# Statistics of two x tiles ahead of the copies, a new order of the first groups, and K before Q in head 0

## The chip, the cores and the metric

The kernel runs on the 8 cores of one Trainium2 chip. Each core has a matrix engine (TensorE, PE in the profile), a vector engine (VectorE, DVE), an activation engine (ScalarE, ACT), a general engine (GpSimd, POOL), which here only issues DMAs, and a sync engine (SyncE, SP), which issues DMAs too. Cores 0 to 3 are one die and cores 4 to 7 the other. The metric is the device time of the slowest core in microseconds.

## The reference

The input x is 4 sequences of 2048 tokens with 4096 features. One layer is computed: an attention block behind a layer norm, then a linear layer with LoRA terms behind a second layer norm, each with a residual.

```python
x = x + attn(layernorm(x), wq, wk, wv, wo)
x = x + ffn(layernorm(x), gate, kernel, bias, lora_A, lora_B, lora_A_shared, lora_B_shared)

# attn: 8 KV heads of 128; q has 4 groups of heads that share K and V
q = x @ wq; k = x @ wk; v = x @ wv
scores = softmax(einsum('bghqd,bhdk->bhqk', q, k) / sqrt(128))
values = einsum('bhqk,bhkd->bhqd', scores, v)
return values @ wo

# ffn
base_out = x @ kernel + bias
A_eff = gate @ lora_A; B_eff = gate @ lora_B      # of one sequence
return base_out + (x A_eff^T) B_eff^T + (x A_shared^T) B_shared^T
```

The einsum of the scores sums over the 4 groups of q, so the kernel adds the four slices of wq of a head first.

## The kernel before

**Division.** A core takes one half (1024 tokens) of one sequence, its own tokens, and computes K and V of the other half too. A tile is 128 tokens. Tiles 0 to 7 are the other half (`x_oth`), tiles 8 to 15 the core's own (`x_own`). A chunk is 512 tokens, so four tiles; `xc[0]` and `xc[1]` hold the normalised, transposed tiles 0 to 3 and 4 to 7, `xc[2]` and `xc[3]` the own ones.

**A tile's way.** SP loads it (2 MB, f32) into one of four buffers `xb` (line 257). VectorE takes its statistics (`bn1`, line 510, eight instructions and two small ones). ScalarE takes a square root (315), VectorE makes scale and bias (`ln_scale`, 501 and 503), ScalarE writes the normalised tile `xtm` in bf16 (`norm1`, 319). TensorE transposes it in 4 parts of 8 blocks into the four banks of `psS` (`ln_t`, 668). VectorE copies parts 0 and 1 into `xc` (519), ScalarE parts 2 and 3 (329); both are called `evac_lt1`. A part of the next tile is transposed only when the same part of the tile before has been copied. In what follows T4 is the transposes of tile 4.

**Groups.** A group is 32 matmuls of 128x512 (6.9 us at full clock) that project one chunk with one weight slice of 128 columns (`proj`, 674). Groups 0 to 31 are K and V of the other half: 16 slices (even ones of wk, odd ones of wv) times 2 chunks. `oth_group(sl, c)` gives a group's number; before, slices 0 to 3 are first taken for chunk 0 (groups 0 to 3), then for chunk 1 (groups 4 to 7). A group of chunk 0 needs T0 to T3 copied, one of chunk 1 T4 to T7. `T_AFTER` says behind which group which tile is transposed. From group 32 on each head has 6 groups, K, Q and V of both own chunks; they are cut in quarters between the score, softmax and value work of the attention. In head 0 the order is K0, V0, Q0, K1, V1, Q1 (`FIRST_HEAD`), the figure being the chunk.

**Weights.** POOL loads slices with a cast from f32 to bf16 into the ring (line 883); slice n of the first 16 goes into slot n % 4. The slot's last user must be done first. Q's slice is the sum of four loads in two halves each (line 899 the first, 901 the three that add), each half waiting for the one before on its semaphore.

**Early order of transfers.** Tiles 0 to 3 are loaded at once; slices 0 and 1 follow when tile 3 has landed. Tile 4 is issued when slice 0 has landed, tile 5 when slice 1 has landed, tile 6 when tile 4 has landed, tile 7 when tile 5 has landed, tile 8 when tile 7 has landed. Slices 2 and 3 are issued when tiles 4 and 5 have landed.

Each engine runs its program in the written order and waits on semaphores, so an instruction that waits holds all behind it on its engine.

Of the kernel before, what the change touches and what calls it, by code (L numbers as in the profile page):

```python
# [22 lines left out]
KiB = 1024  # L23


FIRST_HEAD = [("K", 0), ("V", 0), ("Q", 0), ("K", 1), ("V", 1), ("Q", 1)]
OTHER_HEADS = [("K", 0), ("K", 1), ("Q", 0), ("V", 0), ("V", 1), ("Q", 1)]

LAG = 5
# [11 lines left out]
def oth_group(sl, c):  # L41

    if sl < 4:
        return 4 * c + sl
    if sl < 14:
        return 8 + 2 * (sl - 4) + c
    return 28 + 2 * c + (sl - 14)
# [2 lines left out]

OTH = sorted(((sl, c) for sl in range(16) for c in range(2)), key=lambda a: oth_group(*a))
V_OTH = [gi for gi, (sl, c) in enumerate(OTH) if sl % 2]
T_AFTER = {1: (4,), 2: (5,), 3: (6, 7), 9: (8,), 11: (9,), 13: (10,), 15: (11,), 29: (12,), 30: (13,), 31: (14,)}

LN2T_AFTER = {4: 0, 5: 1, 7: 2, 9: 3, 11: 4, 13: 5, 15: 6}

# [28 lines left out]
def build_nc():  # L85
# [75 lines left out]
    def x_buf(t):  # L161
        return t % 4 if t < 8 else t % 2
# [29 lines left out]
    with contextlib.ExitStack() as stx:  # L192
# [4 lines left out]
        d_x = [sem(f"d_x{i}") for i in range(4)]  # L197
# [45 lines left out]
        def sync_prog(e):  # L243
            e.dma_start(out=idn[:, :], in_=ident).then_inc(d_idn, 16)
            e.dma_start(out=gate_b[:, :], in_=gate_bi).then_inc(d_gate, 16)

            for t in range(16):
                src = x_oth if t < 8 else x_own
                if t >= 4:
                    e.wait_ge(a_norm, t - 3 if t < 10 else t - 1)  # L250
                if t in (4, 5):
                    e.wait_ge(d_ring[t - 4], 16)
                if t in (6, 7):
                    e.wait_ge(d_x[t - 6], 32)
                if t == 8:
                    e.wait_ge(d_x[3], 32)
                e.dma_start(out=xb[x_buf(t)][:, :], in_=src[(t % 8) * 128:(t % 8 + 1) * 128, :]).then_inc(d_x[x_buf(t)], 16)

            e.wait_ge(t_grp, 32)
            for k in range(33):  # L260
                if k >= 2:
                    e.wait_ge(v_lora, k - 1)
                src = lat[k] if k < 16 else lbt[k - 16] if k < 32 else last
                e.dma_start(out=lraw[k % 2][:, :], in_=src).then_inc(d_lraw[k % 2], 16)
            e.wait_ge(v_lout, 2)
            e.dma_start(out=s_tmpb.rearrange("r (a c) -> (r a) c", a=4), in_=lout[:, :]).then_inc(d_tmp, 16)

            def load_xr(qt):
                e.dma_start(out=xr[qt][:, :], in_=x_own[qt * 128:(qt + 1) * 128, :]).then_inc(d_xr[qt], 16)

            def store_xnew(qt):
                e.wait_ge(v_wo, 8 * qt + 8)
                e.dma_start(out=s_xnew[qt * 128:(qt + 1) * 128, :], in_=xr[qt][:, :]).then_inc(d_xnew[qt], 16)

            e.wait_ge(t_grp, own_group(7, "V", 0) + 1)
            load_xr(0)
            load_xr(1)
            for qt in (0, 1):
                store_xnew(qt)
                e.wait_ge(a_norm, 17 + qt)  # L280
                e.wait_ge(d_xnew[qt], 16)
                load_xr(qt + 2)
            e.wait_ge(t_pt, 128)
            e.wait_ge(t_o, 32)
            load_xr(4)
            load_xr(5)
            store_xnew(2)
            store_xnew(3)
            for qt in (4, 5):
                store_xnew(qt)  # L290
                e.wait_ge(a_norm, 17 + qt)
                e.wait_ge(d_xnew[qt], 16)
                load_xr(qt + 2)
            store_xnew(6)
            e.wait_ge(a_norm, 23)
            e.wait_ge(d_xnew[6], 16)
            e.wait_ge(d_tmp, 16)
            e.dma_start(out=B_cat[0:32, :], in_=s_tmpb).then_inc(d_bcat[0], 16)
            store_xnew(7)
            e.wait_ge(a_norm, 24)  # L300
            e.wait_ge(d_xnew[7], 16)
            e.dma_start(out=bias_sb[:, :], in_=bias_b).then_inc(d_bias, 16)

            for idx in range(64):
                nb, t = divmod(idx, 8)
                e.wait_ge(v_out, idx + 1)
                e.dma_start(out=out[t * 128:(t + 1) * 128, nb * 512:(nb + 1) * 512],
                            in_=res[idx % 8][:, :]).then_inc(d_out[idx % 8], 16)
            for i in range(8):
                e.wait_ge(d_out[i], 128)  # L310

        def scalar_prog(e):
# [8 lines left out]
            def norm1(t):  # L321
                sqrt_norm(t, xb[x_buf(t)][:, :], xtm_buf(t)[:, :])

            def evac_lt1(t):
                for g in (2, 3):
                    e.wait_ge(t_lt, 4 * t + g + 1)
                    if t == 12:
                        e.wait_ge(t_grp, 30)
                    e.activation(ln_dst(t)[:, g * 8:(g + 1) * 8, :], psL3(g), AF.Copy).then_inc(a_lt, 1)
# [24 lines left out]
            evac_lt1(2)  # L354
            evac_lt1(3)
            for gi in range(32):
                if gi in (2, 3):
                    norm1(gi + 3)
                evac_oth(gi)
                if gi >= 1 and gi - 1 in V_OTH:  # L360
                    evac_vt_oth(gi - 1)
                if gi == 0:
                    norm1(4)
                elif gi in (1, 2):
                    evac_lt1(gi + 3)
                elif gi == 3:
                    evac_lt1(6)
                    norm1(7)
                    evac_lt1(7)
                    norm1(8)  # L370
                elif gi == 6:
                    norm1(9)
                elif gi in (9, 11, 13):
                    evac_lt1(T_AFTER[gi][0])
                    norm1(T_AFTER[gi][0] + 2)
                elif gi == 15:
                    evac_lt1(11)
                elif gi in (29, 30, 31):
                    norm1(gi - 16)
                    evac_lt1(gi - 17)  # L380
# [30 lines left out]
            for g in range(64):  # L411
                h, r = divmod(g, 8)
                n = g - LAG
# [40 lines left out]
            for k in range(16):  # L454
                n = 59 + k
# [34 lines left out]
        def vector_prog(e):  # L490
# [29 lines left out]

            bn1(0)
            ln_scale(0)
            for t in range(1, 16):
                if 4 <= t <= 8:
                    evac_lt1(t - 1)
                if 10 <= t <= 13:
                    evac_lt1(t - 2)
                if t != 14:
                    bn1(t)
                if t == 13:  # L530
                    bn1(14)
                ln_scale(t)
                if t <= 3:
                    evac_lt1(t - 1)
                if t >= 13:
                    evac_lt1(t - 1)
            evac_lt1(15)

            def max_s(n):
# [35 lines left out]
            for g in range(64):  # L575
                n = g - LAG
# [31 lines left out]
            for k in range(16):  # L608
                n = 59 + k
# [268 lines left out]
        def gpsimd_prog(e):  # L878
# [24 lines left out]
            for n in range(16):  # L903
                if n == 0:
                    e.wait_ge(d_x[3], 16)
                if n in (2, 3):
                    e.wait_ge(d_x[n - 2], 32)
                load_slice(n, (wv if n % 2 else wk)[n // 2])
            load_slice(slice_of(0, "K"), wk[0])
            add_wq(0, 0)  # L910
# [117 lines left out]
```

## Time and profile before

| | |
|---|---|
| median of 3 runs | 1465.62 us (1465.3 to 1683.95) |
| profiled execution | 1464.15 us |
| its span on the slowest core (core 4) | 1462.6 us |
| spans of the 8 cores | 1451.6 to 1462.6 us |
| PE busy | 1384.0 us, 95% |
| DVE, ACT, POOL busy | 606.0, 369.8, 90.4 us |
| moved by DMA | 231.28 MB, mean 158 GB/s |

All times count from the span's start on core 4 unless another core is named. The page's second section shows where TensorE is not busy: of 40 slices of 36.6 us the first four read 1, 6, 6 and 8 tenths, and nearly all others 9. The granted clock reads 9, 8, 7 in the first three slices and 9 (90% or more) in all others.

In a row of the timeline the first number is the start, the second the length in us up to the last end of the run of instructions that is shown merged, and in brackets stands how long the engine was idle before and what ended that.

### The profile page before, as it was taken

Reading aid. Unit: us, or ns where it says so; the run is one execution under the profiler, and the core shown is the slowest. Engines: PE = TensorE matmul, PEld = TensorE weight load, DVE = VectorE, ACT = ScalarE, POOL = GpSimd, SP = SyncE. Lnnn points to the kernel's source line nnn. Section 1 sums busy time; section 2 is a strip of 40 time slices with the busy share of each in tenths; the row PEclk is TensorE's granted clock in tenths of the full one; section 3 lists DMA queues with packets and bytes.
Section 4 is the critical chain, followed back from the end, with each engine's and each line's share of the span. In section 5 each row is a group of like instructions: output and inputs, shape, how many; then the busy total and the mean of one; then the engine's idle time right before and its main releaser. Section 6 shows DMA issues by size and latency. Waiting matters only on the chain.

```text
span 1462.6 us, 20625 instructions; the slowest of 8 cores (1451.6 to 1462.6 us)
## 1 busy us (share of the span) xinstructions
PE 1384.0 (95%) x7936; PEld 700.8 (48%) x7936; DVE 606.0 (41%) x867; ACT 369.8 (25%) x385; POOL 90.4 (6%) x141
## 2 busy tenths in 40 slices
PE   1668999998999999999999999999999999999999
PEld 1434554453455555555555545554444444444443
DVE  5543350021567766765555696741211111111111
ACT  3544341142333333333333346541000000000000
POOL 0000000011110111101110000010000000000000
PEclk9879999999999999999999999999999999999999
DMA  8975984489999998989985546899978476495410
GB/s 242 223 226 108 218 192 72 74 147 148 138 180 172 178 163 157 175 153 140 149 116 86 145 172 176 314 239 210 203 190 151 123 173 131 129 177 111 130 58 37
DMA packets 48142, 231.28 MB, mean 158 GB/s; under 512 B 5616, under 2 KB 5616, under 8 KB 34544
## 3 DMA queue, kind: packets, MB, share of 16 engines
q0 software_dynamic: 19632, 109.32, 49.8%
q1 hardware_dynamic: 19200, 103.86, 20.7%
q10 hardware_dynamic: 9216, 16.78, 4.1%
q8 instruction: 67, 1.10, 0.3%
q14 instruction: 27, 0.22, 0.1%
HBM read 305.44 MB, written 33.82 MB: 232 GB/s over the span
## 4 chain that ended last, share of the span: by engine, by line
PE 85%; DMA 10%; DVE 2%; issue 1%; ACT 1%; SPq 0%; POOL 0%; DVEq 0%; ACTq 0%; POOLq 0%
PE psP L674 35%; PE psS L836 15%; PE psP L836 7%; PE psP L809 5%; PE psT L750 4%; PE psS L737 4%; PE psO L762 3%; PE psO L836 3%; PE psT L836 3%; DMA xb<-x_oth 3%; DMA kerb<-ker 2%; DMA ring<-wq 2%; DMA ring<-wk 2%; PE psS L668 2%; PE psS L858 1%
## 5 line engine op out<-in xcount | busy, mean ns | idle before, releaser
L674 PE MATMUL psP<-xc,ring 128*128 128x512 bf16 x2560 | 592.4, 382 | 16.2 <-DMA ring<-wk 8.0
L674 PEld LDWEIGHTS psP<-xc,ring 128*128 128x128 bf16 x2560 | 246.2, 99 | 292.2 <-issue 27.5
L836 PE MATMUL psS<-kerb,xn2c 128*128 128x512 bf16 x1024 | 226.6, 379 | 0.0
L541 DVE TENSOR_REDUCE asm<-psS 128x1 f32<-128x2048 f32 x64 | 146.5, 2289 | 98.9 <-PE psS L737 98.7
L408 ACT ACTIVATE P<-psS,asm 128x2048 bf16<-128x2048 f32 x64 | 125.9, 1968 | 169.8 <-DVE asm L541 148.4
L836 PEld LDWEIGHTS psS<-kerb,xn2c 128*128 128x128 bf16 x1024 | 97.6, 98 | 120.7 <-issue 7.5
L547 DVE COPY PT<-psT 128x1024 bf16<-128x1024 bf16 x128 | 88.4, 690 | 87.9 <-PE psT L750 87.9
L809 PE MATMUL psP<-wos,O_fm 128*128 128x512 bf16 x512 | 114.4, 379 | 0.6 <-DVE xr L595 0.6
L836 PE MATMUL psP<-kerb,xn2c 128*128 128x512 bf16 x512 | 113.6, 379 | 1.4 <-DMA kerb<-ker 1.4
L651 DVE TENSOR_TENSOR res<-res,psS 128x512 f32<-128x512 f32 x32 | 22.0, 687 | 172.0 <-PE psS L842 172.0
L668 PE MATMUL psS<-idn,xtm 128*128 128x128 bf16 x512 | 40.4, 251 | 50.9 <-ACT xtm L319 50.7
L510 DVE BATCH_NORM_STATS2 stats<-xb 128x6 f32<-128x512 f32 x128 | 77.4, 678 | 26.0 <-DMA xb<-x_oth 20.3
L750 PEld LDWEIGHTS psT<-idn,P 128*128 128x128 bf16 x1024 | 67.2, 98 | 32.5 <-issue 5.8
L750 PE MATMUL psT<-idn,P 128*128 128x128 bf16 x1024 | 78.0, 219 | 3.1 <-DVE PT L547 3.1
L836 PEld LDWEIGHTS psP<-kerb,xn2c 128*128 128x128 bf16 x512 | 48.8, 98 | 61.5 <-issue 5.0
L809 PEld LDWEIGHTS psP<-wos,O_fm 128*128 128x128 bf16 x512 | 49.3, 98 | 57.0 <-issue 1.7
L643 DVE TENSOR_TENSOR res<-res,bias_sb 128x512 f32<-128x512 f32 x64 | 43.7, 685 | 55.0 <-DMA bias_sb<-bias_b 36.0
L319 ACT ACTIVATE xtm<-xb,stats 128x4096 bf16<-128x4096 f32 x16 | 60.8, 3801 | 12.4 <-DVE stats L503 9.8
L668 PEld LDWEIGHTS psS<-idn,xtm 128*128 128x128 bf16 x512 | 37.9, 115 | 54.0 <-issue 53.1
L901 POOL DMA_DIRECT2D ring<-wq x48 | 41.7, 876 | 265.3 <-DMA ring<-wq 255.6
L836 PE MATMUL psO<-kerb,xn2c 128*128 128x512 bf16 x256 | 57.1, 379 | 0.0
L836 PE MATMUL psT<-kerb,xn2c 128*128 128x512 bf16 x256 | 57.1, 379 | 0.0
(81 smaller groups left out, 868.5 us busy)
## 6 DMA issues: line engine op xcount, KB each, us to landing
ring<-wq POOLq DMA_DIRECT2D x64, 512.0 KB, 9.2
kerb<-ker POOLq DMA_DIRECT2D x32, 1024.0 KB, 23.5
xb<-x_oth SPq DMA_DIRECT2D x8, 2048.0 KB, 19.7
ring<-wk POOLq DMA_DIRECT2D x16, 1024.0 KB, 11.7
ring<-wv POOLq DMA_DIRECT2D x16, 1024.0 KB, 14.8
xb<-x_own SPq DMA_DIRECT2D x8, 2048.0 KB, 11.0
xr<-x_own SPq DMA_DIRECT2D x8, 2048.0 KB, 10.3
s_xnew<-xr SPq DMA_DIRECT2D x8, 2048.0 KB, 9.2
```

Of the source, the lines that this page charges most:

```text
L319: e.activation(dst, src, AF.Identity, scale=st(t, 4), bias=st(t, 5)).then_inc(a_norm, 1)
L408: e.activation(P[n % 2][:, :], psS[:, :], AF.Exp, bias=nmx[n % 2], accum_out=sexp[n % 2]).then_inc(a_exp, 1)
L510: op = e.bn_stats(st(t, 16 + 6 * k, 6), xb[x_buf(t)][:, k * 512:(k + 1) * 512])
L541: e.tensor_reduce(nmx[n % 2], psS[:, :], AX.X, ALU.max, negate=True).then_inc(v_max, 1)
L547: e.tensor_copy(PT3[:, half * 8:(half + 1) * 8, (m % 2) * 128:(m % 2 + 1) * 128], psT3).then_inc(v_pt, 1)
L668: op = e.transpose(psL[:, g * 1024 + k * 128:g * 1024 + (k + 1) * 128], src[:, kc * 128:(kc + 1) * 128], idn[:, :])
L674: op = e.matmul(psP[gid % 2], w[:, kc * 128:(kc + 1) * 128], x[:, kc * CH:(kc + 1) * CH], start=(kc == 0), stop=(kc == NKC - 1))
L737: op = e.matmul(psS[:, c * 512:(c + 1) * 512], q, kk[:, (c % 2) * CH:(c % 2 + 1) * CH], start=True, stop=True)
L750: op = e.transpose(psTb[:, k * 128:(k + 1) * 128], P[m % 2][:, blk * 128:(blk + 1) * 128], idn[:, :])
L762: op = e.matmul(psO[:, 0:256], v[:, (blk % 8) * 128:(blk % 8 + 1) * 128], PT3[:, blk, :], start=(blk == 0), stop=(blk == 15))
L809: op = e.matmul(psP[w % 2], O_fm[:, hh * TOWN + qt * 128:hh * TOWN + (qt + 1) * 128], wos[cb][:, hh * 512:(hh + 1) * 512], start=(hh == 0) ...
L836: op = e.matmul(cbank[t], xt[:, kc * CH + (t % 4) * 128:kc * CH + (t % 4 + 1) * 128], kerb[j % 9][:, k * 512:(k + 1) * 512], start=(kc == ...
```

## The change

Four orders change, and no instruction is added or removed.

- Groups 0 to 7: slices 0, 1 and 2 for chunk 0, then 0 and 1 for chunk 1, then 3 for chunk 0, then 2 and 3 for chunk 1. T4 and T5 both follow group 1, T6 and T7 both follow group 2.
- VectorE takes the statistics of tiles 4 and 5, then copies T4 and T5, then does the same with tiles 6 and 7. ScalarE normalises tile 5 before it copies T4, and tile 7 before it copies T6.
- Transfers: tile 6 waits for tile 5 (not 4), tile 7 follows tile 6 without a wait, and slice 3 waits for tile 7 (not 5). Tile 8 still waits for tile 7.
- Head 0: K0, V0, K1, Q0, V1, Q1.

```diff
-FIRST_HEAD = [("K", 0), ("V", 0), ("Q", 0), ("K", 1), ("V", 1), ("Q", 1)]
+FIRST_HEAD = [("K", 0), ("V", 0), ("K", 1), ("Q", 0), ("V", 1), ("Q", 1)]
+
+FIRST_OTH = [(0, 0), (1, 0), (2, 0), (0, 1), (1, 1), (3, 0), (2, 1), (3, 1)]
...
     if sl < 4:
-        return 4 * c + sl
+        return FIRST_OTH.index((sl, c))
...
-T_AFTER = {1: (4,), 2: (5,), 3: (6, 7), 9: (8,), 11: (9,), 13: (10,), 15: (11,), 29: (12,), 30: (13,), 31: (14,)}
+T_AFTER = {1: (4, 5), 2: (6, 7), 9: (8,), 11: (9,), 13: (10,), 15: (11,), 29: (12,), 30: (13,), 31: (14,)}
@@ sync_prog
-                if t in (6, 7):
-                    e.wait_ge(d_x[t - 6], 32)
+                if t == 6:
+                    e.wait_ge(d_x[1], 32)
@@ scalar_prog
             for gi in range(32):
-                if gi in (2, 3):
-                    norm1(gi + 3)
+                if gi == 2:
+                    norm1(6)
                 evac_oth(gi)
                 if gi >= 1 and gi - 1 in V_OTH:
                     evac_vt_oth(gi - 1)
                 if gi == 0:
                     norm1(4)
-                elif gi in (1, 2):
-                    evac_lt1(gi + 3)
-                elif gi == 3:
+                elif gi == 1:
+                    norm1(5)
+                    evac_lt1(4)
+                    evac_lt1(5)
+                elif gi == 2:
+                    norm1(7)
                     evac_lt1(6)
-                    norm1(7)
                     evac_lt1(7)
                     norm1(8)
@@ vector_prog
             bn1(0)
             ln_scale(0)
-            for t in range(1, 16):
-                if 4 <= t <= 8:
+            for t in (1, 2, 3):
+                bn1(t)
+                ln_scale(t)
+                evac_lt1(t - 1)
+            evac_lt1(3)
+            for t in (4, 6):
+                bn1(t)
+                ln_scale(t)
+                bn1(t + 1)
+                ln_scale(t + 1)
+                evac_lt1(t)
+                evac_lt1(t + 1)
+            for t in range(8, 13):
+                bn1(t)
+                ln_scale(t)
+                if t >= 9:
                     evac_lt1(t - 1)
-                if 10 <= t <= 13:
-                    evac_lt1(t - 2)
...
@@ gpsimd_prog
-                if n in (2, 3):
-                    e.wait_ge(d_x[n - 2], 32)
+                if n == 2:
+                    e.wait_ge(d_x[0], 32)
+                if n == 3:
+                    e.wait_ge(d_x[3], 32)
```

The first place is TensorE between the first two groups and the first groups of chunk 1. In the names `xc_43` is chunk 0 and `xc_44` chunk 1, `ring_69` to `ring_72` are slots 0 to 3. Before:

```order
L674 MATMUL psP<-xc_43,ring_70 128x512 x32
L668 MATMUL psS<-idn,xtm_63 128x128 x32
L674 MATMUL psP<-xc_43,ring_71 128x512 x32
L696 MATMUL psT<-idn,vf_94 128x128 x4
L668 MATMUL psS<-idn,xtm_64 128x128 x32
L674 MATMUL psP<-xc_43,ring_72 128x512 x32
L668 MATMUL psS<-idn,xtm_63 128x128 x32
L668 MATMUL psS<-idn,xtm_64 128x128 x32
L674 MATMUL psP<-xc_44,ring_69 128x512 x32
```

And in the change (where the lines 668, 674 and 696 are 683, 689 and 711):

```order
L689 MATMUL psP<-xc_43,ring_70 128x512 x32
L683 MATMUL psS<-idn,xtm_63 128x128 x32
L683 MATMUL psS<-idn,xtm_64 128x128 x32
L689 MATMUL psP<-xc_43,ring_71 128x512 x32
L711 MATMUL psT<-idn,vf_94 128x128 x4
L683 MATMUL psS<-idn,xtm_63 128x128 x32
L683 MATMUL psS<-idn,xtm_64 128x128 x32
L689 MATMUL psP<-xc_44,ring_69 128x512 x32
L689 MATMUL psP<-xc_44,ring_70 128x512 x32
L689 MATMUL psP<-xc_43,ring_72 128x512 x32
```

T5 has moved ahead of slice 2's group, and slice 3's group (`ring_72`) has moved from the place before T6 to behind two groups of chunk 1.

The second place is VectorE from the small instructions of tile 4 to the statistics of tile 6 (`xb_59` to `xb_62` are the four buffers of tiles 4 to 7). Before:

```order
L501 RECIPROCAL stats<-stats 128x1
L503 TENSOR_SCALAR stats<-stats 128x1
L519 COPY xc_44<-psS 128x8x128 x2
L510 BN_STATS stats<-xb_60 128x6 x8
L494 BN_AGGR stats<-stats 128x2
L496 TENSOR_SCALAR stats<-stats 128x1
L501 RECIPROCAL stats<-stats 128x1
L503 TENSOR_SCALAR stats<-stats 128x1
L519 COPY xc_44<-psS 128x8x128 x2
L510 BN_STATS stats<-xb_61 128x6 x8
```

And in the change, from the statistics of tile 5 on:

```order
L514 BN_STATS stats<-xb_60 128x6 x8
L498 BN_AGGR stats<-stats 128x2
L500 TENSOR_SCALAR stats<-stats 128x1
L505 RECIPROCAL stats<-stats 128x1
L507 TENSOR_SCALAR stats<-stats 128x1
L523 COPY xc_44<-psS 128x8x128 x4
L514 BN_STATS stats<-xb_61 128x6 x8
```

The copies of T4 now stand behind the statistics of tile 5, in one piece with those of T5; the statistics of tile 6 stand behind both, and those of tile 7 ahead of the copies of T6.

The third place is TensorE at the start of head 0 (`xc_45` and `xc_46` are the own chunks, `ring_69` K's slice, `ring_71` V's, `ring_70` Q's). Before, and then in the change:

```order
L674 MATMUL psP<-xc_45,ring_71 128x512 x32
L674 MATMUL psP<-xc_45,ring_70 128x512 x32
L674 MATMUL psP<-xc_46,ring_69 128x512 x32
L737 MATMUL psS<-koth_74,qown 128x512 x2
```

```order
L689 MATMUL psP<-xc_45,ring_71 128x512 x32
L689 MATMUL psP<-xc_46,ring_69 128x512 x32
L689 MATMUL psP<-xc_45,ring_70 128x512 x32
L752 MATMUL psS<-koth_74,qown 128x512 x2
```

K's group of the second own chunk has changed places with Q's group of the first.

## Rows read from the trace of the kernel before

**Rows 1.** Spans and granted clock of two cores (all cores view).
```profile
core 4: 1462.6 us, clock 0.983
core 5: 1461.1 us, clock 0.981
```

**Rows 2.** PE by stretch: stretch, its length, PE busy, clock, DMA share, GB/s.
```profile
0.00:117.54 117.54, 57.43 (x388) 0.83 0.79 215
117.54:344.64 227.10, 225.34 (x1276) 1.00 0.74 142
344.64:366.66 22.02, 16.77 (x65) 0.84 0.88 130
366.66:1462.60 1095.94, 1084.48 (x6209) 1.00 0.74 156
```

**Rows 3.** Timeline of PE, 67 to 125 us.
```profile
67.08 1.95 PE L668 MATMUL psS<-idn,xtm 128*128 128x128 bf16 x32
77.03 9.77 PE L674 MATMUL psP<-xc,ring 128*128 128x512 bf16 x32 [8.00 <-DMA ring<-wk]
89.02 7.07 PE L674 MATMUL psP<-xc,ring 128*128 128x512 bf16 x32 [0.22 <-DVE xc L519]
99.43 3.46 PE L668 MATMUL psS<-idn,xtm 128*128 128x128 bf16 x32 [3.34 <-ACT xtm L319]
112.54 3.57 PE L668 MATMUL psS<-idn,xtm 128*128 128x128 bf16 x32 [9.65 <-ACT xtm L319]
117.54 7.07 PE L674 MATMUL psP<-xc,ring 128*128 128x512 bf16 x32 [1.43 <-ACT xc L329]
```

**Rows 4.** Timeline of DVE and ACT, 69 to 107 us.
```profile
69.00 4.83 DVE L510 BATCH_NORM_STATS2 stats<-xb 128x6 f32<-128x512 f32 x8
75.24 0.21 DVE L503 TENSOR_SCALAR stats<-stats 128x1 f32<-128x1 f32 x1
87.57 1.29 DVE L519 COPY xc<-psS 128x1024 bf16<-128x1024 bf16 x2 [12.12 <-PE psS L668]
88.78 4.83 DVE L510 BATCH_NORM_STATS2 stats<-xb 128x6 f32<-128x512 f32 x8
95.38 3.80 ACT L319 ACTIVATE xtm<-xb,stats 128x4096 bf16<-128x4096 f32 x1 [0.74 <-DVE stats L503]
101.89 4.83 DVE L510 BATCH_NORM_STATS2 stats<-xb 128x6 f32<-128x512 f32 x8
```

**Rows 5.** Issues by line: tile 7; then tiles 8 and 9 and the landing of these two.
```profile
L257 SPq DMA_DIRECT2D xb<-x_oth x1: 327/327/327, 67.6 to 67.6; - x1
L257 SPq DMA_DIRECT2D xb<-x_own x2: 328/350/372, 89.6 to 90.1; - x2
DMA to landing us min/median/max: 9.7/13.2/16.7
```

**Rows 6.** Issue of slice 3 (timeline of POOL) and its time to landing.
```profile
68.03 0.53 POOL L883 DMA_DIRECT2D ring<-wv  x1 [10.73 <-DMA xb<-x_oth]
DMA to landing us min/median/max: 20.5/20.5/20.5
```

**Rows 7.** DMA queue of SP from 67.6 to 76.6: packets, MB, share of 16 engines.
```profile
q1 hardware_dynamic: 100, 1.59, 50.4%
```

**Rows 8.** Chain of waits, 317 to 350 us.
```profile
317.65 22.89 DMA ring<-wq
341.06 8.49 DMA ring<-wq
```

**Rows 9.** Timeline of PE, 337 to 367 us.
```profile
337.58 7.07 PE L674 MATMUL psP<-xc,ring 128*128 128x512 bf16 x32
349.89 16.77 PE L674 MATMUL psP<-xc,ring 128*128 128x512 bf16 x64 [5.25 <-DMA ring<-wq]
```

**Rows 10.** Core 5: timeline of PE around the first group of chunk 1, then head 0.
```profile
116.35 7.84 PE L674 MATMUL psP<-xc,ring 128*128 128x512 bf16 x29 [1.43 <-ACT xc L329]
350.00 16.33 PE L674 MATMUL psP<-xc,ring 128*128 128x512 bf16 x64 [4.66 <-DMA ring<-wq]
```

More of the change, by code:

```diff
@@ L522, in vector_prog @@
             ln_scale(0)
-            for t in range(1, 16):
-                if 4 <= t <= 8:
-                    evac_lt1(t - 1)
-                if 10 <= t <= 13:
-                    evac_lt1(t - 2)
[L528 to L531, printed above, removed]
+            for t in (1, 2, 3):
[14 more added lines that the diff above has]
+                if t >= 9:
+                    evac_lt1(t - 1)
+            bn1(13)
+            bn1(14)
+            for t in (13, 14):
                 ln_scale(t)
[L533 to L536, printed above, removed]
+                evac_lt1(t - 1)
+            bn1(15)
+            ln_scale(15)
+            evac_lt1(14)
             evac_lt1(15)
```

## The prediction

> **What bounds the kernel now.** I read the cores first: the time is that of core 4, and core 5 is 1.5 us behind it, so both have to gain [rows 1]. Then the busy time by stretch: from 366.66 us to the end PE is busy 1084.5 of 1095.9 us at full clock, and from 117.54 to 344.64 it is busy 225.3 of 227.1 us. Only two stretches have slack: the first 117.54 us, with 57.4 us busy and clock 0.83, and the 22.0 us from 344.64 on, with clock 0.84 [rows 2]. The change touches both. What PE saves there moves all that follows forward, since the later loads wait for PE's own progress.
>
> In the first stretch the timeline of PE gives a chain [rows 3]. T4 starts at 67.08, slice 2's group waits until 77.03 for its weights, T5 can only follow that group (about 86.9), T6 waits for ScalarE until 99.43, T7 until 112.54 (9.65 us idle), and the first group of chunk 1 starts at 117.54. VectorE tells why T6 and T7 are late: after tile 5's statistics it waits 12.12 us for T5, because the copies of T5 stand ahead of tile 6's statistics, which so begin at 88.78; tile 7's begin at 101.89, though the tile landed at 89.6 (tile 8 waits for it and is issued then) [rows 4, 5]. In the second stretch Q's first group waits 5.25 us for the last half of the weight sum, which the chain of waits follows back to the half that landed at about 340.5 [rows 8, 9].
>
> **Part 1: the opening.** Durations: from the start of a tile's statistics to the start of its normalisation 6.6 us (88.78 to 95.38), normalisation 3.80; VectorE is free again 6.45 us after the start (69.00 to 75.24 + 0.21) [rows 4]. T starts 0.25 us after the normalisation ends (99.18 to 99.43). The next tile's statistics start 2.46 us after T starts (99.43 to 101.89), and from T7's start to the group of chunk 1 it is 5.0 us (112.54 to 117.54) [rows 3, 4].
>
> Tile 5 lands at 67.6 in both (its place in the queue and its neighbours stay; tile 7's issue, which waited for it, shows the time) [rows 5]. In the change nothing stands ahead of its statistics: normalisation 74.2 to 78.0, T5 at 78.25. T5 takes about 3.5 us at the low clock, as T6 and T7 do now, so it ends at 81.8; ScalarE's copies of T4, now behind tile 5's normalisation, are 1.94 us of work and overlap that. Slice 2, there since 77.0, is then 4.8 us early. I price its group as now, 9.77 us, to 91.5. Statistics of tile 6 from 80.7, normalisation 87.3 to 91.1, T6 at 91.8 behind the group and V's four transposes. Tile 7's statistics can start at 87.2, its normalisation at 93.8, T7 at 97.85, the group of chunk 1 at 102.9. It lasts 6.9 us, so it ends at 109.8. That is four groups done, as many as there are now at 117.54: **7.7 us** saved.
>
> Two costs are not in the trace. The first is when tile 7 lands. Tiles 6 and 7 are issued together at 67.6. Tiles 8 and 9, two alone, took 9.7 and 16.7 us to land [rows 5], which gives 84.3 for tile 7. Slice 2 is in flight until about 77, and SP's queue had 50.4% of the engines in those 9 us [rows 7]: up to 4.5 us more, 88.8. The other end is tile 7's present 22.0 us from the same 67.6 with slice 3 beside it, plus the 2.7 us (9.7 less 7.0) of a start that is no longer hidden: 92.3. I take 87.5, nearest to the pair alone with half a slice beside it; that is 0.3 us behind what VectorE allows, and the saving is 7.4. With 92.3 the group of chunk 1 starts at 108.0 and 2.7 are saved. The ends are 2.7 and 7.7. The 2.7 us of start are the row's case for issuing early: tile 6 was queued behind tile 5 before and isn't now. The Trainium skill's page "DMA: Bandwidth & Descriptors", "Rules for kernel authors", says the same (issue early and wait late, so that the fixed setup cost overlaps) and so speaks against this wait; by its roughly 2 us of fixed cost instead of 2.7 tile 7 would land 0.7 us sooner.
>
> The second is PE's clock. PE is idle from 69 to 78 before T5, and after a wait of 8.00 us slice 2's group took 9.77 us against 7.07 [rows 3]. If all of it ran at the low level (1.2 GHz), by the ratio of T7's 3.57 to T4's 1.95 it would take 12.9 us and end at 94.7. ScalarE has to empty it, and V's transposes (1.2 us), before tile 7's square root; the group of chunk 1 would start at about 106, and 4.6 would be saved. With no low clock nothing is gained, since normalisation of tile 6 is the later one. The Trainium skill, "TensorE: Matmul & The Clock Gate", Part 1, says that the throttled clock is the default and activity releases it, with a cold matmul of 512 columns at 426.7 ns; the trace agrees as to the slow start, and by that figure a wholly cold group would be 13.7 us and the saving 3.8.
>
> I take **7.0** for the opening, 0.4 under the chain for ScalarE's queue, where two more evacuations now stand ahead of tile 7.
>
> Moved past on the queues: POOL's slice 3 is issued at 87.5, not 68.03. It is wanted by the third group from 103.2, so at 117.0; 29.5 us against 20.5 that it took [rows 6]. POOL's next issue waits for group 3 anyway. Tile 8, issued at 87.6, shares with slice 3: between 9.7 alone and 22.0 (tile 7, beside a slice and behind a tile) I take 16 us, so 103.6. Its normalisation then ends at 114.0 and stands ahead of group 3's evacuation, which the group at 117.0 needs: 2.4 us to spare. The new order of groups 3 to 7 costs nothing in itself: the slots of slices 0 to 3 are free after groups 3, 4, 6 and 7, where it was 4, 5, 6 and 7.
>
> **Part 2: K before Q.** V's group ends its 32 matmuls at 344.5 (6.9 us for 32 from 337.58); Q starts at 349.89, after 5.25 us of wait, and the 64 matmuls from there take 16.77 us [rows 9] where twice 6.9 and the tail of 0.17 are 13.97: 2.8 us go to the low clock after the wait. In the change K1 runs in the gap, from 344.6 to 351.5, and Q's last half, landed at 349.55 [rows 8], is 1.6 us early. K's weights have long been there and T15 is copied while V runs. The scores wait for a group that has just ended in either order. Saved: 5.25 + 2.8 = **8.05**. All loads of Q's sum are released by groups or by one another, so they move forward with part 1. The other end is that Q's last half doesn't move with PE's 7.0: then PE waits 7.0 - 1.6 = 5.4 us and nothing of part 2 is kept but the place of the wait.
>
> **Sum.** 7.0 + 8.05 = 15.0: core 4 ends at 1447.6. Core 5 has the same two waits, 116.35 and 350.00, with 4.66 + (16.33 - 13.97) = 7.0 in the second [rows 10]; with 7.0 in the first it ends at 1447.1, so core 4 stays the slowest. The execution was 1464.15 for a span of 1462.6, so 1449.1; the median of the runs is 1.5 us above it: **1450.6**.
>
> **Rivals.**
> - *Opening held up*: tile 7 at 92.3, or the slow group. Against it: the DMA engines are full only while a slice is beside the tiles, and slice 3 is gone from there. 2.7 to 4.6 saved there, total about 11.5: 1454. Chance 0.18.
> - *Q's wait comes back*: the halves are slowed by other loads now that PE asks sooner; one took 22.89 us [rows 8], and only 1.6 us are spare. Total 7 to 10: 1457. Chance 0.10.
> - *Slower*: tile 8 shares with slice 3 and lands late; ScalarE's program has its normalisation ahead of group 3's evacuation, and PE stops at the group after next. PE waits for every us by which tile 8 lands after 106.0; it turns the change into a loss from 121 on (15 us later), 33 us after issue, where tile 7 beside a slice took 22.0 [rows 5]. A landing at 125 gives 1450.6 + 19 = 1470. Chance 0.03.
> - *More than forecast*: the start no longer meets the low clock and other cores gain more. 18 to 20 saved: 1446. Chance 0.07.
>
> **Numbers.** The forecast has 0.62 and its own range is 1448 to 1453. With the first rival, the upper part of the second and the last, 1445 to 1458 leaves out about 0.15. A measurement of this kernel tells about 2% (29 us) from no change; faster by more than that needs twice the idle time that the change touches, 0.02; slower by more 0.02; within 0.96.
>
> **What would show it.** T5 at about 78 and ahead of slice 2's group, with no wait for weights behind it; T6 at 92, T7 at 98, the first group of chunk 1 at 103; no wait of PE on slice 3; no wait of PE for wq before the scores, and 28 us for the four groups from T15's end at full clock. Wrong would be: statistics of tile 7 that start after 90, a wait for ring or for ScalarE's evacuation at the groups after 110, or a wait at Q's group in its new place.

## The result and the profile after

The changed kernel runs in 1448.47 us (median of 4 runs, 1448.02 to 1448.93); the kernel before, in the same comparison, ran in 1465.3 and 1465.62. Two more of its runs took 1641.15 and 1683.95 us; runs like these, in which the cores of a die show a lower granted clock and take longer whatever the kernel, are left out of every ratio and comparison below. The ratio is 0.9884 with a 95% interval of 0.986 to 0.9908: 1.2% faster, and clear of 1. The profiled execution took 1448.93 us. Forecast were 1450.6 us and 1445 to 1458.

The cores of the profiled execution:

```profile
core 0: 1447.4 us, clock 0.994
core 4: 1447.0 us, clock 0.989
core 5: 1444.9 us, clock 0.988
```

Cores 4 and 5 gained 15.6 and 16.2 us [rows 1], core 0, which had been the fifth slowest, gained 9.9 and is now the slowest. The page is of core 0. Here is PE by stretch as in rows 2 (stretch, its length, PE busy, clock, DMA share, GB/s), cut at the first group of chunk 1, at the end of V's group in head 0, and 22 us later:

```profile
0.00:102.12 102.12, 46.98 (x353) 0.92 0.89 233
102.12:336.45 234.33, 230.80 (x1284) 1.00 0.76 144
336.45:358.47 22.02, 20.07 (x91) 1.00 0.89 128
358.47:1447.40 1088.93, 1071.68 (x6062) 1.00 0.76 157
```

The third row is part 2 of the change: the clock in those 22 us reads 1.00 where it read 0.84, and PE is busy for 20.1 us where it was 16.8 [rows 2]. The first row is part 1. Busy time that seems missing elsewhere is partly that of matmuls the trace didn't record (7788 of 7936).

PE in the opening (timeline: start, length, engine, line, instruction, count, idle time before and what ended it), to be set beside rows 3; line 683 is the transposes and 689 the groups:

```profile
66.15 1.95 PE L683 MATMUL psS<-idn,xtm 128*128 128x128 bf16 x32 [1.48 <-ACT xtm L321]
77.08 3.57 PE L683 MATMUL psS<-idn,xtm 128*128 128x128 bf16 x32 [8.99 <-ACT xtm L321]
80.87 7.95 PE L689 MATMUL psP<-xc,ring 128*128 128x512 bf16 x31 [0.22 <-issue]
90.32 1.95 PE L683 MATMUL psS<-idn,xtm 128*128 128x128 bf16 x32 [1.27 <-ACT xtm L321]
96.90 3.48 PE L683 MATMUL psS<-idn,xtm 128*128 128x128 bf16 x32 [4.63 <-ACT xtm L321]
102.12 20.66 PE L689 MATMUL psP<-xc,ring 128*128 128x512 bf16 x94 [1.74 <-ACT xc L331]
```

T4, T5, slice 2's group, T6, T7, three groups without a gap. No row waits for a DMA of the ring: the 8.00 us of rows 3 are gone. What ends the waits now is ScalarE, and behind it VectorE, whose rows answer to rows 4:

```profile
66.42 4.84 DVE L514 BATCH_NORM_STATS2 stats<-xb 128x6 f32<-128x512 f32 x8 [4.48 <-DMA xb<-x_oth]
79.66 4.83 DVE L514 BATCH_NORM_STATS2 stats<-xb 128x6 f32<-128x512 f32 x8
86.07 4.84 DVE L514 BATCH_NORM_STATS2 stats<-xb 128x6 f32<-128x512 f32 x8
92.69 3.80 ACT L321 ACTIVATE xtm<-xb,stats 128x4096 bf16<-128x4096 f32 x1 [0.74 <-DVE stats L507]
```

The statistics of tiles 5, 6 and 7 start at 66.42, 79.66 and 86.07; tile 7's directly follow tile 6's, where they were 13.1 us apart [rows 4]. Tile 7 has landed by then, for SP issues tile 8 at 84.42 and POOL slice 3 at 84.87, both of which wait for it (timeline of both):

```profile
84.42 51.70 SPq L259 DMA_DIRECT2D xb<-x_own  x4
84.87 0.53 POOL L898 DMA_DIRECT2D ring<-wv  x1 [28.49 <-DMA xb<-x_oth]
```

At head 0 the timeline of PE has V's group, K's second and Q's first in one row, 94 recorded matmuls with no idle time, and then the scores, to be set beside rows 9. Ahead of them stands what is left, T15's wait:

```profile
327.15 1.50 PE L683 MATMUL psS<-idn,xtm 128*128 128x128 bf16 x24 [2.02 <-ACT xtm L321]
329.55 20.66 PE L689 MATMUL psP<-xc,ring 128*128 128x512 bf16 x94
351.27 0.59 PE L752 MATMUL psS<-koth,qown 128*128 128x512 bf16 x2 [1.06 <-ACT qown L397]
```

### The profile page after: what moved, and what is told of

Same layout as the page of the kernel before. It is cut to its first block, busy times and chain, and to the rows that moved or that the text cites. A ratio compares the mean times of both kernels' runs of the same rounds, so it can differ in the third digit from the quotient of the medians.

```text
span 1447.4 us, 20476 instructions; the slowest of 8 cores (1439.5 to 1447.4 us)
## 1 busy us (share of the span) xinstructions
PE 1369.5 (95%) x7788; PEld 699.9 (48%) x7936; DVE 606.5 (42%) x867; ACT 369.4 (26%) x385; POOL 91.5 (6%) x141
## 4 chain that ended last, share of the span: by engine, by line
PE 85%; DMA 9%; DVE 3%; issue 2%; ACT 1%; SPq 0%; DVEq 0%; POOL 0%; ACTq 0%; POOLq 0%
PE psP L689 36%; PE psS L851 15%; PE psP L851 7%; PE psP L824 4%; PE psT L765 4%; PE psS L752 4%; PE psO L777 4%; PE psT L851 3%; PE psO L851 3%; DMA xb<-x_oth 3%; DMA kerb<-ker 2%; PE psS L683 2%; DMA xr<-x_own 1%; DMA ring<-wv 1%; DVE stats L514 1%
## 5 line engine op out<-in xcount | busy, mean ns | idle before, releaser
L689 PE MATMUL psP<-xc,ring 128*128 128x512 bf16 x2472 | 574.1, 380 | 8.1 <-ACT xc L331 3.4
## 6 DMA issues: line engine op xcount, KB each, us to landing
xb<-x_own SPq DMA_DIRECT2D x8, 2048.0 KB, 13.1
```

What stands on the lines that cost most here:

```text
L689: op = e.matmul(psP[gid % 2], w[:, kc * 128:(kc + 1) * 128], x[:, kc * CH:(kc + 1) * CH], start=(kc == 0), stop=(kc == NKC - 1))
```

## Where the time came from, core by core

One core's row is a poor measure of a part here, since the cores take turns at being late: in this execution tile 5 landed at 62.6 on core 2 and at 68.2 on core 7. So I read three points of all eight timelines: the start of the first group of chunk 1, the start of the first scores, and the end. At the first point four groups are done in the kernel before and three in the change, so the change is charged with one group, 6.9 us (the way to the scores is freed of it). Means over the 8 cores:

```
                              kernel before   change   saved
first group of chunk 1            114.7       101.3    13.4 - 6.9 = 6.5
from there to the scores          248.9       249.6    6.9 - 0.7  = 6.2
from the scores to the end       1093.0      1094.1              -1.1
mean span                        1456.7      1445.0    11.7
slowest core                     1462.6      1447.4    15.2
```

The mean core gained 11.7 us and the slowest 15.2, because the slowest was 5.9 us behind the mean before and 2.4 in the change. Cores 1 and 7, the fastest before, gained 7.1 and 4.6.

The table sets one execution beside one. The change ran again in the second and third group of runs below. There the mean of the cores, over all executions that count, went from 1455.9 to 1440.9 us and from 1456.9 to 1441.9: 15.0 us both times. Their traces have the first group of chunk 1 at 99.2 and 99.3 on the mean instead of 101.3, with tile 5 landing at 63.7 and 63.8 instead of 65.6, and 1092.6 and 1092.7 us behind the scores instead of 1094.1. The way to the scores is 249.7 and 249.3, about as here. So the table gives the opening 2 us too little and the stretch behind the scores 1.5 too much: the change saves about 8.6 us in the opening (114.7 less 99.2 and the group's 6.9; the half change with the old opening, below, has 114.8) and 6.2 to 6.6 on the way to the scores.

## The experiments

They ran in three groups, each on one chip with the kernel before beside it. Times of different groups aren't compared, ratios to the kernel before are. The first group has no run of the whole change.

**Each part alone.**

```diff
 # opening alone: the change with
-FIRST_HEAD = [("K", 0), ("V", 0), ("K", 1), ("Q", 0), ("V", 1), ("Q", 1)]
+FIRST_HEAD = [("K", 0), ("V", 0), ("Q", 0), ("K", 1), ("V", 1), ("Q", 1)]
 # head alone: the kernel before with
-FIRST_HEAD = [("K", 0), ("V", 0), ("Q", 0), ("K", 1), ("V", 1), ("Q", 1)]
+FIRST_HEAD = [("K", 0), ("V", 0), ("K", 1), ("Q", 0), ("V", 1), ("Q", 1)]
```

> The change with head 0 in its old order K0, V0, Q0, K1, V1, Q1; the opening stays changed. Theory A (two parts that add up): the opening is worth 5 to 8 us and stays, Q's wait of 4 to 5.5 us and the low clock behind it come back; a time of 1456 to 1459, and the first scores about 8 us later than in the change, counted from the first group of chunk 1. Rival B (the opening's gain is eaten on the way to the scores by loads that PE now asks for sooner): 1462 to 1465, the way from the first group of chunk 1 to the scores longer by more than 8 us. Rival C (the head's order did little, the opening nearly all): 1449 to 1452.

> The kernel before with head 0 in the order K0, V0, K1, Q0, V1, Q1 and nothing else. Theory A: PE loses the wait for wq (5.25 us on the slowest core) and its clock reads 1.00 in the 22 us from the end of V's group (0.84 before), which is 2.8 us more; 8 us in all, a time of 1456 to 1459. Rival B (the sum of wq only lands later because K's group doesn't wait and the halves are limited by DMA): a wait at Q's group of over 2 us remains, 1460 to 1463. Rival C (the clock's part isn't there): 5 us, 1459.5 to 1461.

Measured: opening alone 0.9938 (0.9898 to 0.9978), head alone 0.9934 (0.9893 to 0.9975); the kernel before had 1462.37 us. Their product is 0.987; both together, measured in the three comparisons, are 0.9884, 0.9902 and 0.9895. So the parts are worth about 9 us each, by intervals that are 12 us wide, and add up to within 2 to 4 us. With the opening alone, Q's wait and the slow matmuls behind it are back (PE on its slowest core, 5):

```profile
330.46 7.07 PE L689 MATMUL psP<-xc,ring 128*128 128x512 bf16 x32
342.78 16.08 PE L689 MATMUL psP<-xc,ring 128*128 128x512 bf16 x64 [5.26 <-DMA ring<-wq]
```

With the head alone they are gone, on all 8 cores (PE on its slowest core, 3: the 96 matmuls of V, K and Q in one row):

```profile
334.79 2.72 PE L668 MATMUL psS<-idn,xtm 128*128 128x128 bf16 x32 [2.31 <-ACT xtm L319]
337.31 21.94 PE L674 MATMUL psP<-xc,ring 128*128 128x512 bf16 x96
360.30 0.59 PE L737 MATMUL psS<-koth,qown 128*128 128x512 bf16 x2 [1.06 <-ACT qown L393]
```

In these two kernels, on one chip, the mean way from the first group of chunk 1 to the scores is 256.3 less the 6.9 of a group, 249.4, with the old head and 242.0 with the new one: the head's order is worth 7.4 us. Theory A holds in both its parts, which gave a little more than it said (medians of 1456.37 and 1455.04 us, where 1456 to 1459 was expected of each). Rivals B and C fall: nothing is eaten on the way (249.4 against 248.9 before), and the head did about half.

**VectorE's order taken back.**

```diff
-            for t in (4, 6):
-                bn1(t)
-                ln_scale(t)
-                bn1(t + 1)
-                ln_scale(t + 1)
-                evac_lt1(t)
-                evac_lt1(t + 1)
+            for t in (4, 5, 6, 7):
+                bn1(t)
+                ln_scale(t)
+                evac_lt1(t)
```

> The change with VectorE's old order for tiles 4 to 7: statistics of a tile, then the copies of that tile's transposes, then the next tile's statistics. Groups, transfers, ScalarE and head 0 as in the change. Theory A (the order of VectorE is what the opening's gain hangs on): tile 7's statistics wait for the copies of T6, so they start at about 93 instead of 86, T7 and the first group of chunk 1 come 6 to 7 us later (108 to 109), and the time is 1454 to 1456. Rival (the order of the groups alone gives the gain, since VectorE has slack): the first group of chunk 1 at 102 to 103, time 1448 to 1450.

Measured: 0.9952 (0.9914 to 0.9989). The first group of chunk 1 starts at 110.6 on the mean of the cores, 11.6 us later than with the opening alone on the same chip (99.0), where 6 to 7 were expected. VectorE on core 0, the slowest:

```profile
68.19 1.29 DVE L523 COPY xc<-psS 128x1024 bf16<-128x1024 bf16 x2 [4.92 <-PE psS L680]
69.40 4.83 DVE L514 BATCH_NORM_STATS2 stats<-xb 128x6 f32<-128x512 f32 x8
93.99 1.39 DVE L523 COPY xc<-psS 128x1024 bf16<-128x1024 bf16 x2 [4.92 <-PE psS L680]
95.31 4.83 DVE L514 BATCH_NORM_STATS2 stats<-xb 128x6 f32<-128x512 f32 x8
```

Tile 7's statistics wait for the copies of T6 (at 95.3), which was expected. What was not expected stands in the first two rows: tile 5's statistics start at 69.40, although the tile is there at 67.5 (SP issues tile 6 then), because the copies of T4 are ahead of them and T4 itself waits for ScalarE. On the mean of the cores T5 starts at 79.4 and T7 at 105.4, where the opening alone has 74.3 and 94.1: 5 us are lost ahead of T5 and 6 between T5 and T7. So the order of VectorE carries all of the opening's gain and more: with the new order of groups and the old one of VectorE, the four groups end 2.7 us later than with nothing changed there (110.6 + 6.9 against 114.8 with the head alone). This shows that the gain needs VectorE's new order. Whether that order gives it without the new order of the groups and of ScalarE was not tried.

**The transfers taken back, in whole and in part.**

```diff
 # only in the run with all of them
-                if t == 6:
-                    e.wait_ge(d_x[1], 32)
+                if t in (6, 7):
+                    e.wait_ge(d_x[t - 6], 32)
 # in both runs
                 if n == 3:
-                    e.wait_ge(d_x[3], 32)
+                    e.wait_ge(d_x[1], 32)
```

> The change with the transfers of before: tile 6 waits for tile 4, tile 7 for tile 5, slice 3 for tile 5. Order of groups, VectorE, ScalarE and head 0 as in the change. Theory A (VectorE's chain from tile 5 sets the opening, tile 7 lands in time only because slice 3 is out of its way): tile 7 lands at 87 to 89.6 instead of 84.4, its statistics start up to 3 us later than 86.1, the first group of chunk 1 at 103 to 106, time 1449 to 1452. Rival D (transfers decide nothing, VectorE is behind anyway): same first group within 1 us and 1448 to 1449. Rival E (tile 6 queued early makes tile 5 or slice 2 late): T5 over 2 us later and a time over 1452.

> The changed kernel with slice 3 waiting for tile 5 again instead of tile 7, while tiles 6 and 7 keep their new waits. Theory A: slice 3 shares the engines with tiles 6 and 7, tile 7 lands at 88 to 92 instead of 84.4, and the first group of chunk 1 comes 2 to 6 us later: 1450 to 1454. With the transfers of before the first group came 2.7 us later on the mean of the cores; if slice 3 is the whole cause this one is the same or, since tile 6 starts cold here, up to 2 us later still. Rival (tile 6's early place in the queue was the cause there): within 1 us of the change.

Measured: 0.9899 (0.9814 to 0.9984) with all transfers as before, too wide to decide; slice 3 alone as before 0.9934 (0.9915 to 0.9954), against 0.9902 (0.9883 to 0.9921) of the change on the same chip, 1449.05 to 1451.61 us against 1445.24 to 1446.39. The traces are sharper. On core 3 of the run with slice 3 early, VectorE waits for tiles 6 and 7:

```profile
81.33 4.84 DVE L514 BATCH_NORM_STATS2 stats<-xb 128x6 f32<-128x512 f32 x8 [1.64 <-DMA xb<-x_oth]
88.64 4.85 DVE L514 BATCH_NORM_STATS2 stats<-xb 128x6 f32<-128x512 f32 x8 [0.85 <-DMA xb<-x_oth]
```

Tile 7 lands at 84.7 to 88.6 over the cores, against 78.3 to 82.7 in the change on that chip, and the first group of chunk 1 starts at 102.4 instead of 99.2. With all transfers as before tile 7 lands at 85.5 to 90.2, and the group starts at 104.0 instead of 99.0 (opening alone, same chip). So slice 3's late place is worth about 3.2 us of the opening. The other 1.8 may be tile 6's and 7's early issue or the difference of chips. T5 came 1.3 us later there (75.6 against 74.3), less than the 2 us of rival E. No harm of issuing tile 6 later shows: tile 7 landed 22.8 us after tile 5 on the mean with slice 3 alone as before, and 23.2 with all transfers as before. In the change it was 17.6.

**Slice 2 later too.**

```diff
                 if n == 2:
-                    e.wait_ge(d_x[0], 32)
+                    e.wait_ge(d_x[1], 32)
```

> The changed kernel with slice 2 waiting for tile 5 instead of tile 4. Theory A (the opening hangs on tile 5's landing, then on VectorE's and ScalarE's chain, up to the landing of tile 7): tile 5 has the DMA engines alone and lands at 62 to 64 instead of 66.3, T5 comes 2.5 to 3.5 us sooner, and slice 2 lands at 78 to 81, behind T5's end. The first group of chunk 1 comes 0 to 1.6 us sooner, since tile 7 can't land much before 84.4. Rival H (slice 2 becomes the last wait of its group): PE waits 1 to 4 us for ring<-wk ahead of its group, T6 is late by as much, and the first group of chunk 1 comes 0 to 3 us later.

Measured: 0.993 (0.9907 to 0.9952), 4 us worse than the change. Rival H holds, and more strongly than it said. PE on core 6:

```profile
73.80 3.57 PE L683 MATMUL psS<-idn,xtm 128*128 128x128 bf16 x32 [4.46 <-ACT xtm L321]
84.02 9.22 PE L689 MATMUL psP<-xc,ring 128*128 128x512 bf16 x31 [6.64 <-DMA ring<-wk]
```

T5 does come sooner, 72.9 against 74.5 on the mean, where 2.5 to 3.5 us were expected, but the group then waits 4.5 to 7.1 us for its slice, and PE does T6 only behind it. The first group of chunk 1 starts at 102.1 against 99.2. Slice 2 has no time to give.

**PE's clock in the opening.** PE is given matmuls that serve nothing in its idle time; their results are thrown away.

```diff
                 for t in T_AFTER.get(gi, ()):
+                    for i in range(N):
+                        e.matmul(psO[:, :], ring[0][:, i * 64:i * 64 + 128], xc[0][:, 0:CH], start=True, stop=True)
                     ln_t(t, xtm_buf(t))
```

First with N of 36 ahead of T5 and 18 ahead of T7, then with 24, 12 and 18 ahead of T5, T6 and T7.

> The changed kernel with matmuls that serve nothing, in PE's idle time: 36 of 128x512 between T4 and T5 and 18 between T6 and T7, written to the bank psO, which nothing uses then. Their results are thrown away. Theory C (the low clock of T5 and of slice 2's group is covered by ScalarE and VectorE, that of T7 is on the path): T7 takes 2.0 instead of 3.5 us, the first group of chunk 1 comes 1 to 2 us sooner than in the change, slice 2's group takes 7 us instead of 8, with no effect of its own. The time falls by 1 to 2 us. Rival F (the idle clock costs nothing, since T7 is paced by the copies of both engines): within 0.5 us of the change. Rival G (the extra matmuls run into T5 or T7 where these are ready sooner on some cores): 1 to 3 us slower.

> As the run with idle matmuls, but fewer of them: 24 ahead of T5, 12 ahead of T6, 18 ahead of T7, where PE is idle for 5 to 8, 3.5 and 4.6 us. Theory C: T5, T6 and T7 all at 1.95 us, none of them later than in the change, and 3.8 us instead of 5.0 from T7 to the first group of chunk 1; the first group 1 to 1.5 us sooner than in the change and the time as much less. Rival F: nothing, within 0.5 us.

Measured: the first 0.9908 (0.9888 to 0.9927) against 0.9902 of the change, the second 0.9881 (0.9866 to 0.9896) against 0.9895 (0.9879 to 0.991). In the first the added matmuls were too many, rival G (PE on core 3, line 724 is theirs):

```profile
77.81 7.07 PE L689 MATMUL psP<-xc,ring 128*128 128x512 bf16 x32
88.61 3.57 PE L683 MATMUL psS<-idn,xtm 128*128 128x128 bf16 x32 [3.50 <-ACT xtm L321]
91.97 5.19 PE L724 MATMUL psO<-xc,ring 128*128 128x512 bf16 x18
97.00 1.95 PE L683 MATMUL psS<-idn,xtm 128*128 128x128 bf16 x32
```

T6 ran slow after a gap of 3.5 us, the 18 did too (5.19 us, where 18 at full clock are 4.05), and T7 followed them at 97.0 with no idle time, so tile 7 had been ready before. But it shows two things: slice 2's group at full clock (7.07 us) only lengthens PE's wait ahead of T6, so its clock costs nothing; and a T7 of 1.95 us shortens the way from T7 to the first group of chunk 1 from 5.0 to 3.8 us. T5's clock costs as well: tile 6's statistics start 2.58 us after a T5 of 3.57 and 1.92 after one of 1.95. In this run the first group started later all the same, at 100.5 against 99.2.

With the better numbers it starts at 97.9 on the mean against 99.3, 1.4 us sooner as expected, and the time is 1 to 2 us less (1444.2 to 1445.46 us against 1446.32 to 1447.63; the intervals of the ratios overlap).

**T15 later.** This one was made for a wait that the change leaves, and which is longest on the cores that end last.

```diff
                 proj_own(h, 3 * r)
...
-                if g == 1:
-                    ln_t(15, xtm_buf(15))
...
                 proj_own(h, 3 * r + 2)
+                if g == 1:
+                    ln_t(15, xtm_buf(15))
```

> The changed kernel itself once more, as the yardstick of this group: 0.986 to 0.992 of the kernel before.

> The changed kernel with T15 behind the second quarter of V's group instead of ahead of the first, 3.5 us later in PE's program. Theory J (on the slowest cores PE waits 1.5 to 2.5 us for ScalarE at T15, since tile 15 lands late, and this is what part 2 gives back): no wait at T15, the way from the first group of chunk 1 to the scores 248.4 us or less on all cores instead of up to 252. A part of it may come back at Q's group, whose last half was only about 1.6 us early. Time 1 to 2 us less than the change. Rival K (Q's wait takes all of it): the same time, with a wait for wq of 1 to 2.5 us. Rival L (K's group now waits for the copies of T15): a wait for VectorE or ScalarE ahead of K's second group, and no gain.

> Both edits together, T15 later and the fewer idle matmuls. If theories C and J hold, 2 to 3 us less than the change; if Q's last half is what ends both, 0 to 1 us less, with a wait for wq at Q's group.

Measured: 0.9895 (0.9879 to 0.991) for the change, 0.9891 (0.9873 to 0.9909) for T15 later, which is no difference; 0.987 (0.9857 to 0.9884) for both edits. In the change core 4 ends last, with this wait:

```profile
328.06 1.50 PE L683 MATMUL psS<-idn,xtm 128*128 128x128 bf16 x24 [2.55 <-ACT xtm L321]
```

With T15 later no core waits there, and none waits for the copies ahead of K's second group (rival L falls). Three of the eight wait for Q instead, 0.46 to 1.44 us (core 1):

```profile
328.52 10.52 PE L689 MATMUL psP<-xc,ring 128*128 128x512 bf16 x48
340.49 7.07 PE L689 MATMUL psP<-xc,ring 128*128 128x512 bf16 x32 [1.44 <-DMA ring<-wq]
```

The way from the first group of chunk 1 to the scores is 246.8 to 249.2 us, where the change had 246.8 to 251.9, on the mean 248.4 against 249.3. So theory J holds for the wait and rival K for a part of it. In the traced execution this was offset by the opening, whose first group of chunk 1 was 1.1 us later on the mean (100.4 against 99.3), ahead of anything that the edit touches. Why the other runs were no faster (1445.19 and 1447.63 us) is open.

**The version with both edits beats the change**: 1442.95 us against 1447.16, about 4 us, and all its runs (1442.36 to 1445.1) are under all of the change's (1446.32 and more). Its slowest cores:

```profile
core 1: 1441.0 us, clock 0.998
core 5: 1441.3 us, clock 0.993
```

The mean of the first group of chunk 1 is 98.1 (99.3 in the change), that of the way to the scores 247.1 (249.3), and the waits for Q are 0.35 to 0.85 us on three cores. T15 later alone left the way at 248.4, so 1.3 us of it are the idle matmuls', and they lie in the first three groups of chunk 1, which run slow in the change on five of the eight cores. Core 4 in the change of this group, then with both edits:

```profile
100.25 22.92 PE L689 MATMUL psP<-xc,ring 128*128 128x512 bf16 x96 [1.43 <-ACT xc L331]
97.74 20.88 PE L689 MATMUL psP<-xc,ring 128*128 128x512 bf16 x96 [1.47 <-ACT xc L331]
```

With the idle matmuls the row takes 20.9 us or less on all eight cores. Without T15's edit this doesn't show in the way to the scores (249.1 against 249.3), since PE then waits longer at T15, 1.4 us on the mean against 1.1.

**The change itself, as a yardstick in the second group.**

> The changed kernel itself, on the chip of this group of runs, as the yardstick of the others: 0.986 to 0.991 of the kernel before.

Measured: 0.9902 (0.9883 to 0.9921), 1445.81 us, its first group of chunk 1 at 99.2 on the mean.

## Why the prediction was right or wrong, point by point

**The step that failed: what a measurement can tell.** The prediction put a chance of 0.96 on "within 2%", with the sentence that a measurement of this kernel tells about 2% from no change. It was read from nothing. The runs of before that were at hand, 1465.3 and 1465.62, lie 0.02% apart, those of the change 0.06% (1448.02 to 1448.93), and the interval of the ratio is 0.5% wide. The 15 us that the same text forecast, 1.0%, was thus a gain that a comparison shows: the three of the change with the kernel before gave 0.9884, 0.9902 and 0.9895, each with an interval that ends below 0.993. Yet the chances said "no change", while the forecast range, 1445 to 1458, lay wholly below the kernel before. They should have followed the sum: faster about 0.9. Nothing here gains 2%, but 2% was no bound of this kernel's measurement.

**Part 1, the opening: mechanism right, the size too small by up to 2 us, one price off and one effect not seen.** Forecast for T5, T6, T7 and the first group of chunk 1 were 78.25, 91.8, 98.15 and 103.2; core 0 has 77.08, 90.32, 96.90 and 102.12. Seven us were taken. The mean of the cores is 6.5 in this execution, about 8.6 by the two repeats, and 8.9 in the comparison of the two half changes on one chip (99.0 + 6.9 against 114.8).
- Tile 5's landing was said to stay at 67.6. It was 64.1 on core 4, while the mean of the cores went from 64.3 to 65.6: single cores move by 3 us and more, either way. That took core 4 11 us forward in the opening instead of 7, and is why it isn't the slowest now. The sum was made on one core's rows.
- Tile 7 was taken to land at 87.5; it landed at 81.7 to 85.1, and 16.9 to 19.1 us after tile 5, nearer to the two tiles alone (16.7) than the 19.9 that I chose, and VectorE, not the landing, sets the start of its statistics. The 2.7 us of an exposed start did not show as a cost (22.8 us from tile 5's landing to tile 7's with it, 23.2 without), while slice 3's removal gave 3 us. The rule of the Trainium skill's "DMA: Bandwidth & Descriptors", "Rules for kernel authors", issue early, would have spoken for the old transfers; the runs went the other way. With slice 3 early the DMA engines were 94% busy on core 3 from 66 to 88, and what was issued early was not what was needed first.
- Slice 2's group took 7.95 us on core 0, not 9.77. The clock there cost nothing, as the idle matmuls show. Its cost lay in three other places. In T7 it was 1.2 us of the 5.0 that the prediction took for the way from T7 to the group, and in T5 0.5 us of the 2.46 that it took from a start of T to the next tile's statistics; both were in the sum without being named. The third was put at nothing: the prediction priced the groups behind T7 at full clock, and on five of eight cores the first three of them took 22.3 to 23.0 us instead of 20.9. The Trainium skill, "TensorE: Matmul & The Clock Gate", Part 1, has the throttled clock as the default; the trace agrees in that T5 and T7, after 8.99 and 4.63 us of idle time, took 3.57 and 3.48 us, and T6, after 1.27 us, 1.95.
- No wait on slice 3 and none on group 3's evacuation: as forecast. The slower rival had no sign in any run.

**Part 2, K before Q: mechanism right, the term of 8.05 us too large.** Wait and low clock are both gone on all 8 cores in every kernel with the new order. It was priced at 8.05 us from core 4's rows. The mean core had a wait of 4.9 us, not 5.25, and 2.5 us of slow matmuls, not 2.8, which makes the 7.4 us that the half changes give. The change has only 6.2 to 6.6 on this way. The rest is lost ahead of Q: about 0.9 us to the slow first groups of chunk 1, and 0.4 to T15's wait, which is 1.4 us on the mean of the cores and was 1.0 before. The 1.6 us by which Q's last half was said to be early is confirmed: moving PE 2 us forward there brings waits of 0.46 to 1.44 us.

**The tail.** "What PE saves moves all that follows forward" held to 1.1 us on the mean, but core 0 lost 3.6 us behind the scores (1096.1 us from there to the end, 1092.5 before). About 3.2 of it are waits of PE that it did not have before: one for VectorE, which works on the reloaded x (`xr`) at the attention's output projection, and one for the weights of the linear layer (`kerb`) (waits of PE behind 380 us: who waited for whom, us in total, times, longest):

```profile
PE psP L824 <- DVE xr L610: 1.7, 2, 1.1
PE psP L851 <- DMA kerb<-ker: 1.5, 1, 1.5
```

Core 4 had the second before (1.4 us), core 0 not. In all the later runs no core took more than 1094.6 us from the scores to the end, so the 1096.1 belongs to this execution. What made it stays open.

**The sum** came out close partly by luck. Its two terms missed in opposite directions: the opening gave 8.6 us instead of 7.0, the way to the scores 6.2 to 6.6 instead of 8.05, and together that is the 15.0 that the mean core gained in both repeats. In the execution shown the mean core gained only 11.7, and the slowest still 15.2, since core 4 caught up. The median is 2.1 us under the forecast 1450.6 mostly because the prediction set it 1.5 us above the profiled execution, as it was before, and in the change it is 0.5 below (1448.47 against 1448.93).

## What to carry to other kernels

Where an engine alternates between producing for the next stage and copying for the last, look for the copy that waits for a slower engine and holds a piece of work whose input is already there: here a gain of 9 us was gone when that order was taken back. Give the DMA engines what is needed first while they are full, and let a stretch of independent matmuls stand in front of the group whose weights land last; a wait of 5 us also cost 2.5 us of slow matmuls behind it. State chances against the spread of the runs at hand, and size a part on all cores and on more than one execution, since the slowest core is partly the one that was unlucky.

## What the runs showed of the hardware

After an idle gap of 4.6 us 32 transposes took 3.48 us, after one of 1.27 us 1.95; after 3.5 us of idle time T6 took 3.57. The gap alone doesn't decide between 2 and 3 us: in the change T4 took 1.95 us after 3.01 us on core 3 and 3.47 us after 2.20 us on core 6. Filling gaps with useless matmuls that end before the real work is ready brought the first group of chunk 1 forward by 1.4 us; a few too many put it back by 1.3. The low clock also reached past the transposes: 96 matmuls behind a T7 that had run slow took up to 23.0 us instead of 20.9. And the same program on the same chip had its first group of chunk 1 at 96.7 on one core and 101.8 on another, with tile 5 landing there at 61.3 and 65.8.
